# 41 matmuls per chunk instead of 42, with two sums on VectorE and a new order around the first convolution

## What was changed

The deviations take 3 matmuls: one per row parity with the paired operand, and one (into a bank of its own, `psL`) that multiplies the unpaired high part of both parities with the low part of the combined weights. ScalarE copies that bank to `u_lo`, and VectorE adds it to the two halves of u, where ScalarE copied u before. The variance's two matmuls stand between the two halves of the first convolution, and ScalarE's root ahead of the evacuation of that convolution. The sync engine issues the pairing DMAs ahead of the stores of t. At the start the first image is loaded in halves over two queues, small constants are loaded and waited for apart, the batch-norm constants come first on VectorE, and the split of the first convolution's weights comes after the group coefficients.

```diff
-            load_x(0, 0)
+            for h in range(2):
+                sp.dma_start(half_of_x0(0, h)[0], half_of_x0(0, h)[1]).then_inc(x0_in[h], 16)
             for n in range(2):
                 sp.dma_start(w_f[n], conv_w[n]).then_inc(s_convw[n], 16)
...
                         sp.wait_ge(t_done, g + 1)
+                        pair_up(it, k)
                         store(t_t, t_view, it, k, t_out)
-                        pair_up(it, k)
...
+                    if n and between:
+                        between()
...
+            def conv1(it, k, between=None):
+                g, c = it * SLOTS + k, k % CPI
+                image = it * UNROLL + k // CPI
+                pe.wait_ge(xn_l, image * CPI + min(c + 2, CPI))
+                need(pe, h_h, g - 1)
+                conv(ps1[k % 2], xn_hi, xn_lo, 0, ODD_START[c], ODD_COUNT[c], 1, between).then_inc(c1_done, 1)
...
             def deviations(it, k):
                 g = it * SLOTS + k
+                n = (k - D_LAG) % 2
                 pe.wait_ge(paired, 64 * (g - D_LAG + 1))
                 need(pe, sq_f_done, g - D_LAG)
                 need(pe, u_done, g - D_LAG)
-                pe.matmul(psE[:, 0:CN], lo_even, pair_hl[:, 0, :], start=True, stop=False)
-                pe.matmul(psE[:, 0:CN], w_even, pair_hl[:, 0, :], start=False, stop=True)
-                pe.matmul(psO[:, 0:CN], lo_odd, pair_hl[:, 1, :], start=True, stop=False)
-                pe.matmul(psO[:, 0:CN], w_odd, pair_hl[:, 1, :], start=False, stop=True).then_inc(d_done, 1)
+                pe.matmul(psE[:, 0:CN], w_even, pair_hl[:, 0, :], start=True, stop=True)
+                pe.matmul(psO[:, 0:CN], w_odd, pair_hl[:, 1, :], start=True, stop=True)
+                pe.matmul(psL[:, 0:CN], wc_lo, t_hi[:, n, :], start=True, stop=True).then_inc(d_done, 1)
...
             def turn(it, last):
                 for k in range(SLOTS + (DRAIN if last else 0)):
                     g, c = it * SLOTS + k, k % CPI
                     pair = gn_pair(it, k, last) if k < SLOTS else None
-                    if k + 1 < SLOTS or not last:
-                        conv1(it, k + 1)
+                    within = k + 1 < SLOTS or not last
+                    if within:
+                        conv1(it, k + 1, (lambda: variance(it, k)) if began(it, k, V_LAG) else None)
                     if pair and c == 1:
                         group_mean(*pair)
                     late_d = last and k == SLOTS + D_LAG - 1
                     if late_d:
                         deviations(it, k)
-                    if began(it, k, V_LAG) and k - V_LAG < SLOTS:
+                    if not within and k - V_LAG < SLOTS:
                         variance(it, k)
...
+            act.dma_start(vec, vecs).then_inc(s_vec, 16)
+            for dst, src in ((group_avg, mats[3]), (v_sb[0:KEYS, :, :], v_keys)):
                 act.dma_start(dst, src).then_inc(s_params, 16)
+            for h in range(2):
+                act.dma_start(half_of_x0(1, h)[0], half_of_x0(1, h)[1]).then_inc(x0_in[h], 16)
+            for n, m in ((0, 3), (4, 6)):
+                act.dma_start(mat[:, n:m, :], mats[n:m].rearrange("n p m -> p n m")).then_inc(s_rest, 16)
...
+            def root(it, k):
+                g = it * SLOTS + k
+                n = (k - V_LAG) % 2
+                act.wait_ge(v_done, g - V_LAG + 1)
+                need(act, rs_done, g - V_LAG - 1)
+                act.activation(sd_t[:, n, :], psV[:, 0:CN], ACT.Sqrt, bias=eps).then_inc(sd_done, 1)
+            def squares(it, k):
+                g = it * SLOTS + k
+                n = (k - D_LAG) % 2
+                act.wait_ge(d_done, g - D_LAG + 1)
+                need(act, sq_l, g - D_LAG - 1)
+                need(act, v_done, g - D_LAG - 1)
+                for half, bank in zip(halves, (psE, psO)):
+                    i = act.activation(sq_f[half, n, :], bank[half, 0:CN], ACT.Square)
+                i.then_inc(sq_f_done, 1)
+                act.wait_ge(sq_f_done, g - D_LAG + 1)
+                act.activation(sq_hi[:, n, :], sq_f[:, n, :], ACT.Copy).then_inc(sq_h, 1)
+                need(act, u_done, g - D_LAG)
+                act.activation(u_lo, psL[:, 0:CN], ACT.Copy).then_inc(u_copied, 1)
...
+                            if began(it, k, V_LAG):
+                                root(it, k)
                             evacuate1(it, k + 1)
-                    if began(it, k, V_LAG) and k - V_LAG < SLOTS:
-                        n = (k - V_LAG) % 2
-                        act.wait_ge(v_done, g - V_LAG + 1)
-                        need(act, rs_done, g - V_LAG - 1)
-                        act.activation(sd_t[:, n, :], psV[:, 0:CN], ACT.Sqrt, bias=eps).then_inc(sd_done, 1)
+                    if began(it, k, V_LAG) and k - V_LAG < SLOTS and k >= SLOTS - 1 and last and k != late:
+                        root(it, k)
                     if began(it, k, D_LAG) and k - D_LAG < SLOTS:
-                        n = (k - D_LAG) % 2
-                        act.wait_ge(d_done, g - D_LAG + 1)
-                        need(act, sq_l, g - D_LAG - 1)
-                        need(act, v_done, g - D_LAG - 1)
-                        need(act, wx_done, g - D_LAG - 1)
-                        for half, bank in zip(halves, (psE, psO)):
-                            i = act.activation(sq_f[half, n, :], bank[half, 0:CN], ACT.Square)
-                        i.then_inc(sq_f_done, 1)
-                        act.wait_ge(sq_f_done, g - D_LAG + 1)
-                        act.activation(sq_hi[:, n, :], sq_f[:, n, :], ACT.Copy).then_inc(sq_h, 1)
-                        for half, bank in ((halves[1], psE), (halves[0], psO)):
-                            i = act.activation(u_t[half, n, :], bank[half, 0:CN], ACT.Copy)
-                        i.then_inc(u_done, 1)
+                        squares(it, k)
+                    if last and k == late:
+                        root(it, k)
...
-            group_stats(0, 0, 0)
-            group_aggregate(*first_image)
-            split_weights(0)
-            group_deviation(*first_image)
...
+            group_stats(0, 0, 0)
+            group_aggregate(*first_image)
+            group_deviation(*first_image)
...
             group_coef(*first_image)
+            split_weights(0)
             split_weights(1)
...
+                    if began(it, k, D_LAG) and k - D_LAG < SLOTS:
+                        n = (k - D_LAG) % 2
+                        dve.wait_ge(u_copied, g - D_LAG + 1)
+                        need(dve, wx_done, g - D_LAG - 1)
+                        for half, bank in ((halves[1], psE), (halves[0], psO)):
+                            i = dve.tensor_tensor(u_t[half, n, :], bank[half, 0:CN], u_lo[half, :], ALU.add)
+                        i.then_inc(u_done, 1)
```

More of the change, by code:

```diff
@@ L73 @@
 UNIT = STOK // 2
-OPERAND_WORDS = 2 * (PAIRS + ODD_PAIRS) * PW + 2 * 2 * 2 * 3 * P + 10 * CN + 5 * P
+OPERAND_WORDS = 2 * (PAIRS + ODD_PAIRS) * PW + 2 * 2 * 2 * 3 * P + 10 * CN + 4 * P
 WORK_WORDS = SLOTS_B * STOK - OPERAND_WORDS
@@ L148, in build_program @@
         pair_hl = cut_r(2, CN)
-        w_even, w_odd, lo_even, lo_odd = cut_r(P), cut_r(P), cut_r(P), cut_r(P)
+        w_even, w_odd, wc_lo = cut_r(P), cut_r(P), cut_r(P)
         average = cut_r(P)
@@ L155, in build_program @@
         wx_t = cut(2, PAIRS * W)
+        u_lo = cut(CN)
         mat = cut(6, P)
@@ L200, in build_program @@
         ps = [ctx.enter_context(nc.psum_tensor(f"bank{k}", [P, 512], F32)) for k in range(8)]
-        ps1, ps2, psE, psO, psV, psW, psG = ps[0:2], ps[2], ps[3], ps[4], ps[5], ps[6], ps[7]
+        ps1, ps2, psE, psO, psV, psL, psG = ps[0:2], ps[2], ps[3], ps[4], ps[5], ps[6], ps[7]
         s_zero = sem("buffers_zeroed")
+        s_vec, s_rest, s_eps = sem("vectors_loaded"), sem("other_matrices_loaded"), sem("eps_written")
+        x0_in = [sem(f"x0_loaded{h}") for h in range(2)]
         s_params, s_vt = sem("parameters_loaded"), sem("recurrent_weights_loaded")
@@ L220, in build_program @@
         d_done, sq_f_done, sq_h, v_done, sd_done = sem("d_and_u_done"), sem("sq_ready"), sem("sq_hi_ready"), sem("var_done"), sem("sd_done")
-        rs_done, u_done, wx_done, wxs_done = sem("rs_done"), sem("u_copied"), sem("wx_done"), sem("wx_stats")
-        paired = sem("t_hi_and_lo_paired")
+        rs_done, u_done, wx_done, wxs_done = sem("rs_done"), sem("u_summed"), sem("wx_done"), sem("wx_stats")
+        paired, u_copied = sem("t_hi_and_lo_paired"), sem("u_lo_copied")
         t_out = [sem(f"t_stored{k}") for k in range(2)]
@@ L246, in build_program @@
         wx_flat = wx_dram.rearrange("s p l m i -> (s p) (l m i)")
-        FILLED = 9
+        FILLED = 8
         MATS = 14
@@ L347, in t_place, with half_of_x0 @@
             return slots_of(SLOTS_ALL - 3 + slot if slot < EARLY_T else slot - EARLY_T)
+        def half_of_x0(par, h):
+            rows = slice(h * PAIRS // 2, (h + 1) * PAIRS // 2)
```

(66 more changed lines are left out.)

## What the kernel has to compute

```python
# x: (32, 64, 56, 56) float32
def _conv_block(x, ...):              # group norm comes first: _L0_conv_ref(_gn(x), ...)
    out = relu(bn(conv3x3(x, w1)))
    out = bn(conv3x3(out, w2))
    return relu(out + x)

x = x + _conv_block(_gn(x))           # _gn: 32 groups of 2 channels
t = _to_tokens(x)                     # (32, 3136, 64): a token is one place of the image
t = t + attention(...)                # a constant per channel and head for the v given here
t = t + _L1_ffn_ref(_ln_t(t), W, V, gamma, beta)

def _ln_t(v, eps=1e-05):              # layer norm over the 64 channels
    m = mean(v, axis=-1); s = var(v, axis=-1)
    return (v - m) / sqrt(s + eps)

def _L1_ffn_ref(x, W, V, gamma, beta):
    Wx = einsum('bti,hi->bth', x, W)
    Wx = (Wx - mean) * rsqrt(var + 1e-05) * gamma + beta      # over all batches and tokens
    # then y_t = sigmoid(Wx_t + y_(t-1) @ V.T) along the tokens; the y_t are the result
```

## Baseline

| | |
|---|---|
| median of 3 runs | 1231.24 us (1229.58 to 1231.34) |
| profiled execution | 1231.7 us, span 1229.9 us |
| TensorE matmul (PE) busy | 1154.0 us, 94% of the span, 6017 instructions |
| VectorE (DVE) busy | 865.9 us, 70% |
| ScalarE (ACT) busy | 903.5 us, 73% |
| GpSimd (POOL) busy | 754.5 us, 61% |
| chain that ended last | PE 83%, POOL 9%, DVE 3% |
| longest idle of VectorE | 253.2 us before the reciprocal, released by ScalarE's root |

### Its profile

The page is one execution under the profiler, slowest core; times in us unless marked ns, Lnnn a source line. Parts: engine busy times, 40 slices in busy tenths (PEclk is TensorE's granted clock), DMA queues, the critical chain, the costliest instruction groups (busy, mean ns, idle before and its releaser), DMA issues.

```text
span 1229.9 us, 21146 instructions
## 1 busy us (share of the span) xinstructions
PE 1154.0 (94%) x6017; PEld 1090.0 (89%) x6017; DVE 865.9 (70%) x1254; ACT 903.5 (73%) x1825; POOL 754.5 (61%) x690
## 2 busy tenths in 40 slices
PE   5999999999999999999999999999999995999860
PEld 4999999999999999999999999999999994655540
DVE  5476767676767666676667666666676777998768
ACT  3688888888888888888878878787888863776530
POOL 3566666666666666666666666666666651069991
PEclk9999999999999999999999999999999997999985
DMA  9366666766666666668686868686866459849997
GB/s 146 74 127 129 124 135 126 135 132 128 131 128 131 127 130 128 131 129 182 129 183 127 183 128 183 130 182 128 183 130 157 103 107 282 321 151 364 419 392 297
DMA packets 404172, 207.67 MB, mean 169 GB/s; under 512 B 359904, under 2 KB 393600, under 8 KB 402048
## 3 DMA queue, kind: packets, MB, share of 16 engines
q1 hardware_dynamic: 402976, 206.37, 71.4%
q10 hardware_dynamic: 1120, 0.50, 0.2%
HBM read 78.35 MB, written 77.07 MB: 126 GB/s over the span
## 4 chain that ended last, share of the span: by engine, by line
PE 83%; POOL 9%; DVE 3%; issue 2%; DMA 1%; ACT 1%; SPq 0%; POOLq 0%; DVEq 0%
PE bank L539 69%; POOL wxA L845 5%; PE bank L633 3%; POOL wxB L845 2%; PE bank L556 2%; PE bank L564 2%; PE bank L565 2%; PE bank L567 2%; PE bank L566 2%; PE bank L557 2%; DVE wxB L1047 1%; DMA wxB<-t_scratch 1%; POOL extra L845 1%; DMA work<-x 1%; ACT wxA L758 1%
## 5 line engine op out<-in xcount | busy, mean ns | idle before, releaser
L539 PE MATMUL bank<-operands 128*128 128x392 f32 (+2 forms) x4608 | 875.0, 347 | 2.0 <-POOL operands L783 2.0
L539 PEld LDWEIGHTS bank<-operands 128*128 128x128 f32 x4608 | 843.7, 189 | 9.0 <-issue 2.4
L1000 DVE RECIPROCAL extra<-extra 128x392 f32<-128x392 f32 x128 | 332.3, 2596 | 253.2 <-ACT extra L719 253.2
L697 ACT ACTIVATE work<-bank,extra 64x56 f32<-64x56 f32 (+2 forms) x192 | 110.1, 573 | 167.9 <-PE bank L539 167.0
L798 POOL TENSOR_TENSOR operands<-work,operands 128x392 fp32r<-128x392 f32 x128 | 132.5, 1035 | 130.6 <-DVE operands L968 130.6
L798 POOL TENSOR_TENSOR operands<-extra,operands 128x392 fp32r<-128x392 f32 x128 | 132.2, 1033 | 120.3 <-ACT operands L730 120.0
L790 POOL TENSOR_TENSOR operands<-work,operands 128x392 fp32r<-128x392 f32 (+1 forms) x128 | 126.4, 988 | 100.5 <-ACT operands L697 100.5
L810 POOL TENSOR_TENSOR work<-extra 128x392 f32<-128x392 f32 x128 | 123.3, 964 | 31.4 <-DVE extra L1000 30.1
L732 ACT ACTIVATE extra<-bank 64x392 f32<-64x392 f32 x256 | 126.3, 493 | 4.6
L727 ACT ACTIVATE extra<-bank 64x392 f32<-64x392 f32 x256 | 125.5, 490 | 5.1 <-PE bank L567 3.5
L783 POOL TENSOR_TENSOR operands<-work,operands 128x392 fp32r<-128x392 f32 x128 | 120.4, 962 | 12.3 <-ACT operands L681 12.3
(11 more groups left out here) (105 smaller groups left out, 1114.1 us busy)
## 6 DMA issues: line engine op xcount, KB each, us to landing
operands<-operands SPq DMA_DIRECT2D x512, 98.0 KB, 2.2
work<-x SPq DMA_DIRECT2D x64, 392.0 KB, 6.2
t_scratch<-work SPq DMA_DIRECT2D x256, 98.0 KB, 2.7
wx_scratch<-work SPq DMA_DIRECT2D x64, 392.0 KB, 5.8
wxB<-wx_scratch SPq DMA_DIRECT2D x9, 1568.0 KB, 12.6
wxA<-wx_scratch SPq DMA_DIRECT2D x7, 1568.0 KB, 6.8
wxB<-t_scratch SPq DMA_DIRECT2D x14, 784.0 KB, 11.4
wxA<-t_scratch SPq DMA_DIRECT2D x14, 784.0 KB, 9.4
```

The costliest lines, as they stand in the source:

```text
L539: mm = pe.matmul(o[:, a - first:b - first, :], wk[:, n_conv, half, blk, dx, :], src[:, rows, dx:dx + W], start=(n == 0), stop=(n == last))
L697: i = act.activation(dst, src, ACT.Relu, scale=bnc[part, 0:1], bias=bnc[part, 1:2])
L1000: dve.reciprocal(rs_t[:, n, :], sd_t[:, n, :]).then_inc(rs_done, 1)
```

## On the chip

Change in run time: +0.33%.

The changed kernel takes 1234.6 us (median of 17 runs, 1231.6 to 1239.2) against 1231.1 us for the kernel before (17 runs, 1229.4 to 1233.3). The ratio is 1.0033, 95% interval 1.0024 to 1.0042: slower by a third of a per cent. The profiled execution spans 1236.2 us.

The account below looks back on a forecast made before the run. The prediction took TensorE, busy for all 935 us from 30 to 965 us, as the bound. 1231.2 - 22.6 (matmuls) - 2 (start) + 3 (stalls) = 1209.6 us; it forecast 1209 us, 1203 to 1218 in 8 of 10 cases.

Parts of the forecast that it names:

- as long as nothing new is waited for: 30 to 965 us: TensorE is always busy, so a matmul left out counts in full on this condition.
- One matmul fewer is worth 0.177 us per chunk, 22.6 us in all.: Chunks: two corrections with the low half of the combined weights become one; 0.177 us over 128 chunks, 22.6 us gained.
- VectorE's sums fit, since it stays below TensorE's busy time.: 30 to 965 us: two sums out of PSUM add 1.24 us per chunk, 150 us; VectorE busy about 790 us.
- Short stalls of 2 to 4 us because order grows tight (the variance earlier, the sums ahead of the group coefficients).: Chunks that also prepare the next image: variance about 1.6 us earlier, sums ahead of group coefficients; stalls cost 2 to 4 us.
- strongest way to the other side: Every chunk: low squares 0.4 us late for the variance, 51 us lost against 25 gained, 1258 us; chance of slower 0.05.
- The start gains 2 us.: Start: statistics begin with half an image, 1.5 us of weight splitting leave the first convolution's path; 2 us gained.

## Review

### Why the prediction was wrong

**The main cause.** The prediction was 1209 us, faster; the kernel takes 1234.6 us against 1231.1. The step that failed is that a matmul left out counts in full "as long as nothing new is waited for": the order of the DMA issues, which the change also turned round, has no term in the sum, and it took 14.6 us, the largest part of the gain. A second part, 10.6 us, went to VectorE's sums, which the prediction took to fit. With the pairing DMAs ahead of the store, the load of the next image, once in 4 chunks, moves behind the store and right in front of the next pairing. In the trace of the changed kernel the load is issued at 502.26 us and the next pairing at 504.05 us; the pair lands at 511.45 us, and TensorE idles 0.86 us for it, until 511.49 us. With the load alone moved ahead of the store, the kernel took 1220.0 us instead of 1234.6; with only the store put ahead of the pairing again, 1223.2 us; the kernel before, with nothing but this order changed, took 1237.6 us instead of 1231.1 to 1231.4. The Trainium skill, page "DMA: Bandwidth & Descriptors", section "Queues, rings and completion order", says that on each DMA engine descriptors are consumed in ring order; the trace is in line with it, in that a pairing issued 1.8 us behind the load needs 7.4 us from first issue to the landing of its last part, and one issued 4.8 us behind it, with a store between, 4.5 us (501.85 to 506.34 in the kernel before).

**One matmul fewer is worth 0.177 us per chunk, 22.6 us in all.** Right. With the load moved and VectorE's two sums taken out (their low part left out of the result), TensorE is never idle from 30 to 965 us and needs 7.58 us per chunk against 7.76 before: 0.18 us. That kernel took 1209.4 us, 21.7 us under the kernel before beside it (1231.1). That it lies at the very time that was forecast is in part luck: the sum had 3 us of stalls and 2 us gained at the start, and this kernel has no stalls in the chunks and a start that is 1.2 us later (first convolution at 21.45 instead of 20.22 us).

**VectorE's sums fit, since it stays below TensorE's busy time.** The price was right (1.24 us per chunk foreseen, 1.13 measured; VectorE busy 758 us of the 935 from 30 to 965 us where 790 were foreseen), the conclusion was not. The sums cost 10.6 us: 1220.0 us with the load moved, and 1209.4 us with the sums taken out as well and ScalarE copying u as before. VectorE works in order, so that the sums stand ahead of tokens and group coefficients, which others wait for. How this looks once in 16 chunks, on the timeline of the changed kernel:

```profile
539.59 1.14 DVE L1041 TENSOR_TENSOR extra<-bank,work 64x392 f32<-64x392 f32 x2
...
541.03 0.36 DVE L924 TENSOR_SCALAR work<-extra,work 128x2 f32<-128x2 f32 x2
...
541.45 0.71 ACT L699 ACTIVATE work<-work 128x392 f32<-128x392 f32 x1 [1.81 <-DVE work L924]
...
547.61 1.03 POOL L829 TENSOR_TENSOR operands<-extra,operands 128x392 fp32r<-128x392 f32 x1 [0.50 <-ACT operands L737]
...
548.69 0.45 PE L560 MATMUL bank<-operands 128*128 128x392 f32 x1 [0.39 <-POOL operands L829]
```

The sums delay the group coefficients (L924), these the preparation of the next image on ScalarE (L699), this the squares, and the variance (L560) waits for their low part (L829). From the first deviations to the last, the kernel with the load moved takes 11.1 us longer with the sums than without. 5.7 us of it stand at the variance, as on this timeline; 1.8 us are one late pairing; 2.2 us stand at the last two deviations, which wait 7.0 us for the sums themselves, where without the sums they wait 5.1 us for a DMA; the rest is spread over the convolutions. The late pairing may be chance: the kernel with the load moved, the sums and the old start had no such wait.

**Short stalls of 2 to 4 us because order grows tight (the variance earlier, the sums ahead of the group coefficients).** The chain was the right one, and the size was somewhat low. In the changed kernel's trace the variance waits for the low squares seven times in the chunks, about 0.5 us each, and twice at the end of the stage, 5.9 us in all; the kernel before has only the two at the end, 3.7 us. Counted from one matmul's start to the next, those in the chunks cost the 5.7 us named above. They need both the sums and the earlier variance: without the sums they go, and they are also gone with the variance back behind the convolution and ScalarE's root back behind the evacuation. But that kernel, with the store ahead of the pairing, took 1253.2 us instead of 1223.2. The root then comes later, with it the reciprocal, and behind it in VectorE's order the sums and the tokens; TensorE's waits for the pairing grow to 22.6 us. The prediction's strongest way to the other side, low squares that come 0.4 us late in every chunk, did not come about: in the changed kernel they are ready 1.5 us ahead of the variance (median of chunks 8 to 119; 3.0 us before), and only about one chunk in 16 falls short.

**The start gains 2 us.** Wrong in sign, and small. The first convolution begins at 21.67 us instead of 20.22. The timeline of the changed kernel's start:

```profile
7.89 1.07 ACTq L676 DMA_DIRECT2D extra<-mats  x1
9.04 1.28 ACT L680 ACT_TABLE_LOAD   x1 [9.04 <-issue]
10.34 0.48 ACT L680 ACTIVATE extra<-extra 128x1 f32<-128x1 f32 x2
10.85 0.17 DVE L936 RECIPROCAL extra<-extra 128x2 f32<-128x2 f32 x1 [6.97 <-ACT extra L680]
...
11.72 1.97 DVE L894 BATCH_NORM_STATS2 work<-work 128x6 f32<-128x392 f32 x4
...
21.67 15.55 PE L550 MATMUL bank<-operands 128*128 128x448 f32 x72 [0.97 <-POOL operands L814]
```

ScalarE issues more DMAs and is not free for its first root until 9.04 us. VectorE now wants this root before the statistics, waits 6.97 us for it, and begins them at 11.72 us, where it began at 9.91. The image came no sooner either: its last part landed at 11.95 us in the changed kernel and at 9.88 us before. The Trainium skill, page "DMA: Bandwidth & Descriptors", section "Issuing engines are not separate DMA queues", says that DMAs of any issuing engine run on the same 16 DMA engines and interleave; the trace agrees, as two issuing engines brought the first image 2.1 us later, with other loads among its parts. With the whole old start in the kernel with the load moved, the first convolution began at 20.22 us, and the time was 1216.4 us instead of 1220.0, though those two intervals overlap.

**The end.** From the begin of the last deviations to VectorE's final aggregate the changed kernel takes 13.4 us (1026.33 to 1039.77), and before it was 12.0 (1022.04 to 1034.03). The prediction had no term for it. The timeline before:

```profile
1022.04 0.69 PE L564 MATMUL bank<-operands 128*128 128x392 f32 x1 [4.20 <-DMA operands<-operands]
...
1024.40 0.59 ACT L719 ACTIVATE extra<-bank,extra 128x392 f32<-128x392 f32 x1 [3.95 <-PE bank L557]
1024.89 0.98 ACT L727 ACTIVATE extra<-bank 64x392 f32<-64x392 f32 x2
1025.03 2.60 DVE L1000 RECIPROCAL extra<-extra 128x392 f32<-128x392 f32 x1 [2.71 <-ACT extra L719]
```

and in the changed kernel:

```profile
1026.33 0.66 PE L576 MATMUL bank<-operands 128*128 128x392 f32 x1 [5.75 <-DVE extra L1041]
...
1027.69 0.99 ACT L734 ACTIVATE extra<-bank 64x392 f32<-64x392 f32 x2 [4.99 <-PE bank L578]
...
1029.66 0.58 ACT L725 ACTIVATE extra<-bank,extra 128x392 f32<-128x392 f32 x1
1030.28 2.60 DVE L1035 RECIPROCAL extra<-extra 128x392 f32<-128x392 f32 x1 [2.81 <-ACT extra L725]
```

In this one step the change puts ScalarE's root (L719, now L725) behind the squares (L727, now L734) and the copies. The reciprocal begins 3.95 us behind the deviations instead of 2.99, and 4.46 us behind them in the kernel without the sums, whose end also takes 13.4 us. From the reciprocal on, the end takes 9.0 us before and without the sums, and 9.5 us with them. So the traces put the loss down to the root's place, and with the sums also to VectorE's order behind it; no run moved the root alone.

**The sum.** From the first matmul of the first deviations to that of the last, 127 chunks on, it is 979.8 us before (42.28 to 1022.04), 982.4 in the changed kernel (43.89 to 1026.33), 966.4 with the load moved (42.39 to 1008.78) and 955.3 without the sums as well (42.07 to 997.39). So the missing matmuls are worth 24.4 us there, 1.9 of it a shorter wait at the last but one deviations; the load's place takes 16.1 us back and the sums 11.1, together more than all. The start adds 1.6 us and the end 1.4. With the 2.7 us left between the two (982.4 against 979.8) these make 5.7 of the 6.3 us between the spans of the two profiled executions; the medians are 3.5 us apart, as the profiled execution of the changed kernel was one of its slower ones (1238.0 us).

### What to carry to other kernels

When work is taken off the engine that sets the pace, look at which waits end with the least margin, and not only at busy shares: here the pairing landed 1.3 us before its matmul (506.34 against 507.64 us), and nothing in the busy shares told of it. In a queue that issues small urgent DMAs and large patient ones, the large one belongs right behind the urgent one, as far as possible from the next urgent one; here a store that was issued ahead of the load, 1.5 us of the queue's time, cost 14.6 of 1234.6 us. VectorE was busy for 81% of the span and still too full for those who waited behind the added work, which cost 10.6 us.

### What the runs showed that was not expected

- A DMA issue itself grew long behind a large load: the first pairing issue took 2.38 us right behind the load, and 0.52 us where the load was 4.9 us away.
- With the sums on VectorE and the store ahead of the pairing, the old places of variance and root cost 30 us (1253.2 against 1223.2), though the kernel before runs with those places and TensorE is never idle from 30 to 965 us. In the kernel before the tokens were rounded 2.1 us before the pair buffer came free, on average of chunks 8 to 119 (end of the cast against end of the deviations before); with the sums and the old places this fell to 0.6 us, and to a lateness of 0.8 us in the second and third chunk of every eight.
- The start varies by as much as the new order cost it. In the profiled execution of the kernel before, the first 72 matmuls of the convolutions took 15.38 us; the granted clock was 0.50 (1.2 of 2.4 GHz) from 20.65 to 24.07 us. With the same start in the kernel with the load moved they took 13.87 us. With the new start they took 15.55 us in the changed kernel and 13.95 or 13.96 us in the four others. So the begin of the first convolution tells of the order of the start, and its end does not.
